# Last layer norm, logits and routing as one pipeline over eight chunks; expert lists from token counts

**Trace summary.** The page is one execution under the profiler, slowest core; times in us unless marked ns, Lnnn a source line. Parts: engine busy times, 40 slices in busy tenths (PEclk is TensorE's granted clock), DMA queues, the critical chain, the costliest instruction groups (busy, mean ns, idle before and its releaser), DMA issues. The chain is left out here.

```text
span 3354.2 us, 51792 instructions
## 1 busy us (share of the span) xinstructions
PE 2916.2 (87%) x17808; PEld 2289.8 (68%) x17808; DVE 1888.4 (56%) x3213; ACT 1567.7 (47%) x2889; POOL 646.2 (19%) x649
## 2 busy tenths in 40 slices
PE   5699999869669999789999999999999999763384
PEld 4544444358547777578888888888888888662253
DVE  5388888451377777755555545555455554547521
ACT  5257777744169999733333333333333333221010
POOL 2412222100310000022222222222222222100264
PEclk9889999979689999889999999999999999855555
DMA  4865553000100000000000000000000000022366
GB/s 150 225 89 78 78 78 53 5 15 0 33 20 0 0 0 0 10 11 10 9 9 9 9 9 9 9 1 9 9 9 9 9 9 8 3 94 68 76 145 127
DMA packets 149182, 125.64 MB, mean 37 GB/s; under 512 B 16848, under 2 KB 134128, under 8 KB 148528
## 3 DMA queue, kind: packets, MB, share of 16 engines
q1 hardware_dynamic: 140640, 109.46, 14.9%
q0 software_dynamic: 8448, 14.99, 2.5%
HBM read 82.55 MB, written 46.06 MB: 38 GB/s over the span
## 5 line engine op out<-in xcount | busy, mean ns | idle before, releaser
L744 DVE TENSOR_REDUCE score_pm<-score_SM 128x1 f32<-128x512 f32 (+3 forms) x608 | 364.2, 655 | 124.0 <-PE score_SM L613 72.9
L1399 POOL TENSOR_TENSOR lin_o2sum<-lin_o2sum,lin_o 128x512 f32<-128x512 f32 x128 | 165.4, 1292 | 1047.2 <-ACT lin_o L1435 1047.2
L704 ACT ACTIVATE score_PR<-score_SE 128x512 f32<-128x512 f32 (+1 forms) x640 | 309.8, 557 | 106.5 <-PE score_SE L638 103.0
L1614 DVE SCALAR_TENSOR_TENSOR lin_go<-lin_gT,lin_O 128x512 f32<-128x512 f32 x128 | 87.9, 687 | 477.4 <-ACT lin_o L1435 477.4
L1470 PE MATMUL lin_PJ<-C_XH,lin_WH 128*128 128x512 f32 x1032 | 342.1, 412 | 13.1 <-DVE lin_WL L1574 13.1
L1470 PE MATMUL lin_PJ<-C_XL,lin_WH 128*128 128x512 f32 x1032 | 320.2, 391 | 0.0
L1470 PE MATMUL lin_PJ<-C_XH,lin_WL 128*128 128x512 f32 x1032 | 319.6, 391 | 0.0
L1631 DVE TENSOR_TENSOR lin_acc<-lin_OUT,lin_acc 128x512 f32<-128x512 f32 x256 | 176.9, 691 | 140.4 <-PE lin_OUT L1505 138.9
L610 PE MATMUL score_SM<-score_KR,score_QR 96*128 96x512 bf16 (+3 forms) x768 | 230.3, 341 | 27.6 <-DMA score_V<-v_rows 25.3
L1418 ACT ACTIVATE lin_qT<-lin_PJ 128x512 f32<-128x512 f32 x129 | 76.9, 596 | 378.5 <-PE lin_PJ L1470 378.5
L1241 DVE TENSOR_TENSOR experts_h<-experts_sq,experts_CW 128x512 f32<-128x512 f32 x256 | 176.0, 688 | 93.1 <-ACT experts_sq L1155 92.9
(11 more groups left out here) (332 smaller groups left out, 6679.2 us busy)
## 6 DMA issues: line engine op xcount, KB each, us to landing
score_QR<-q_parts SPq DMA_DIRECT2D x96, 128.0 KB
score_KR<-k_parts SPq DMA_DIRECT2D x96, 128.0 KB
kept_GU<-L_ffn_gate_up_proj SPq DMA_DIRECT2D x48, 192.0 KB
v_rows<-qkv_vt SPq DMA_DIRECT2D x32, 256.0 KB, 2.6
score_V<-v_rows SPq DMA_DIRECT2D x16, 512.0 KB
C_w<-L_attn_w_qkv SPq DMA_DIRECT2D x51, 128.0 KB, 2.2
q_parts<-qkv_parts SPq DMA_DIRECT2D x16, 384.0 KB, 2.7
k_parts<-qkv_parts SPq DMA_DIRECT2D x16, 384.0 KB, 2.6
```

The lines of the kernel that those rows point to most:

```text
L704: nc.scalar.activation(PR[:, st % BUFS, h, 0:width], SE[:, e % RING, 0:width], ACT.Exp, scale=SCALE)\
L744: nc.vector.tensor_reduce(pm[:, n % 2, h0:h0 + nh, t, k0 // CHUNK], SM[:, count % RING, 0:nh * nk].rearrange("p (h k) -> p h k", h=nh), AX ...
```

**Old kernel.**

- measured time, median of 3: 3350.36 us (3346.89 to 3351.26)
- the profiled execution's own time: 3355.95 us
- its span: 3354.2 us
- PE busy: 2916.2 us (87%)
- DVE busy: 1888.4 us (56%)
- ACT busy: 1567.7 us (47%)
- POOL busy: 646.2 us (19%)
- granted TensorE clock, mean: 0.894

**Task.**

```python
x = x + _L1_attn_ref(_layernorm(x), ...)
# last layer, on _layernorm(x):
logits = x @ gate_weight.T                                   # 4096 x 128
logits = jnp.where(old_to_new[None, :] == -1, -jnp.inf, logits)   # 48 of 128 are kept
probs = jax.nn.softmax(logits, axis=-1)
top_v, top_i = jax.lax.top_k(probs, 8)
top_v = top_v / jnp.sum(top_v, axis=-1, keepdims=True)
sel_new = old_to_new[top_i]
flat_e = sel_new.reshape(-1)
oh = (flat_e[:, None] == jnp.arange(E)[None, :]).astype(jnp.int32)
pos = jnp.sum(jnp.cumsum(oh, axis=0) * oh, axis=-1) - 1      # place in the expert's list
valid = pos < CAP                                            # only the first 96 tokens
xb = zeros.at[flat_e, pos_c].set(x[tok])
h = jax.nn.silu(g) * u                                       # g, u: xb through gate_up_proj
out = jnp.einsum('eci,ehi->ech', h, down_proj)
final = zeros.at[tok].add(y * w[:, None])
```

**Modification.** The layer norm, logits and router phases become one phase, `ranking_phase`, which works on chunk g in software-pipelined steps: lines, transposes and high and low halves in step g, logits and top eight in step g+1, the places of the tokens in the experts' lists in step g+2, comparisons in g+3, scaled comparisons in g+4, and the products that fill the lists in g+5. The gate's columns are first reduced to the 48 kept ones by a matmul with a zero-one matrix, and a penalty is added by a matmul. The place of a token in an expert's list is a count: matmuls with a matrix of eighths and a triangular one add up the selections of earlier tokens. The place is split in a high and a low part, each is compared with constants (A and B), and 24 matmuls a chunk put the token's numbers at these places in SL. The exponentials are taken of the 48 logits less their maximum. The stores of the lines and of the weights come in chunks, behind the store of X and the blanks in the order of the sync engine.

```diff
-def kept_router_phase(nc, a, X, lg, known, ident, identb, rows, out, odd, idx):
...
+def ranking_phase(nc, raw, o2n, X, ident, rows, out, odd, idx):
...
+    RUNS = 4
+    RT, RC = TILES // RUNS, CHUNKS // RUNS
+    HI, LO = CAP // 8, 8
+    EG = KEPT // 8
+    COLS = TPC * KEPT
+    ROUND = 1.5 * 2 ** 23
+    TAKEN = -3.0e38
...
+            sp.dma_start(o2n[0], o2n[1]).then_inc(o_loaded, 16)
+            sp.dma_start(raw[0], raw[1]).then_inc(g_loaded, 16)
             sp.dma_start(out[0:T, :].rearrange("(t p) n -> p t n", p=P), X[:]).then_inc(stored, 16)
...
+            for i in range(STEPS):
+                g = now(i, 0)
+                if g is not None:
+                    sp.wait_ge(lines_ready, g + 1)
+                    sp.dma_start(rows[g * CHUNK:(g + 1) * CHUNK, 0:D].rearrange("(t p) n -> p t n", p=P),
+                                 lines[:, g % 2]).then_inc((stored0, stored1)[g % 2], 16)
+                g = now(i, 4)
+                if g is not None:
+                    sp.wait_ge(pool_w, g + 1)
+                    sp.dma_start(rows[g * CHUNK:(g + 1) * CHUNK, D:ROW].rearrange("(t p) n -> p t n", p=P),
+                                 w[:, tiles_of(g), :]).then_inc(stored, 16)
+            sp.wait_ge(stored0, 16 * (CHUNKS // 2))
+            sp.wait_ge(stored1, 16 * (CHUNKS // 2))
+            sp.wait_ge(stored, 16 * (5 + CHUNKS))
...
+            for i in range(STEPS):
+                g = now(i, 2)
+                if g is not None:
+                    pool.wait_ge(dve_sel, g + 1)
+                    nc.gpsimd.tensor_tensor(tally[:, 0], sel[:, g % 2, 0, :], sel[:, g % 2, 1, :], ALU.add)\
+                        .then_inc(pool_tally, 1)
+                    nc.gpsimd.tensor_tensor(tally[:, 1], sel[:, g % 2, 2, :], sel[:, g % 2, 3, :], ALU.add)\
+                        .then_inc(pool_tally, 1)
+                    pool.wait_ge(act_ex, g + 1)
+                    if g >= 3:
+                        pool.wait_ge(dve_total, g - 2)
+                    nc.gpsimd.tensor_tensor(es[:, g % 3], ex[:, g % 2], sel[:, g % 2], ALU.mult).then_inc(pool_es, 1)
+                    pool.wait_ge(pool_tally, 3 * g + 2)
+                    nc.gpsimd.tensor_tensor(tally[:, 2], tally[:, 0], tally[:, 1], ALU.add).then_inc(pool_tally, 1)
+                    pool.wait_ge(pool_tally, 3 * g + 3)
+                    if g >= 1:
+                        pool.wait_ge(pool_before, g)
+                        pool.wait_ge(pe_pos, g)
+                    nc.gpsimd.tensor_tensor(before[:, (g + 1) % 2], before[:, g % 2], tally[:, 2], ALU.add)\
+                        .then_inc(pool_before, 1)
+                g = now(i, 4)
+                if g is not None:
+                    pool.wait_ge(dve_share, g + 1)
+                    nc.gpsimd.tensor_tensor(w[:, tiles_of(g), :], es[:, g % 3],
+                                            total[:, g % 2].to_broadcast([P, TPC, KEPT]), ALU.mult).then_inc(pool_w, 1)
+                    pool.wait_ge(dve_b, g + 1)
+                    if g >= 3:
+                        pool.wait_ge(pe_slots, g - 2)
+                    nos = tile_no[:, tiles_of(g), :].rearrange("p (o t) e -> p o (t e)", o=1)
+                    nc.gpsimd.tensor_tensor(BB[:, g % 3, LO:2 * LO], B[:, g % 2], nos.to_broadcast([P, LO, COLS]),
+                                            ALU.mult).then_inc(pool_bt, 1)
+                g = now(i, 2)
+                if g is not None:
+                    pool.wait_ge(dve_u, g + 1)
+                    if g >= 1:
+                        pool.wait_ge(pool_hi, g)
+                    nc.gpsimd.tensor_scalar(t2[:], u[:, g % 2], 0.5625, ROUND, ALU.subtract, ALU.add)\
+                        .then_inc(pool_round, 1)
+                    pool.wait_ge(pool_round, g + 1)
+                    if g >= 2:
+                        pool.wait_ge(dve_a, g - 1)
+                    nc.gpsimd.tensor_scalar(hi[:, g % 2], t2[:], ROUND, None, ALU.subtract).then_inc(pool_hi, 1)
+                    pool.wait_ge(pool_hi, g + 1)
+                    if g >= 2:
+                        pool.wait_ge(dve_b, g - 1)
+                    nc.gpsimd.tensor_tensor(lo[:, g % 2], u[:, g % 2], hi[:, g % 2], ALU.subtract).then_inc(pool_lo, 1)
...
+            for i in range(STEPS):
+                g = now(i, 0)
+                if g is not None:
+                    pe.wait_ge(lines_ready, g + 1)
+                    if g >= 1:
+                        pe.wait_ge(low_ready, g)
+                    for k in range(KD):
+                        for j in range(TPC):
+                            ins = nc.tensor.transpose(tr[:, k, j * P:(j + 1) * P], lines[:, g % 2, j, k * P:(k + 1) * P],
+                                                      ident[:])
+                    ins.then_inc(transposed, 1)
+                g = now(i, 1)
+                if g is not None:
+                    pe.wait_ge(low_ready, g + 1)
+                    if g >= 2:
+                        pe.wait_ge(dve_left, g - 1)
+                        pe.wait_ge(act_ex, g - 1)
                     b = g % 2
-                    if g >= 2:
-                        pe.wait_ge(act_s, g - 1)
+                    nc.tensor.matmul(LG[:, b, 0:COLS], ones[0:1, :], pen[:].to_broadcast([1, TPC, KEPT]),
+                                     start=True, stop=False, skip_group_check=True)
                     for t in range(TPC):
-                        nc.tensor.transpose(WT[:, b, t * P:(t + 1) * P], left[:, g * TPC + t, :], ident[:])
-                        ins = nc.tensor.transpose(ST[:, b, t * P:(t + 1) * P], sel[:, g * TPC + t, :], identb[:])
-                    ins.then_inc(pe_t, 1)
-                if g >= 1:
-                    q, b = g - 1, (g - 1) % 2
-                    pe.wait_ge(act_s, q + 1)
-                    if q >= 1:
-                        pe.wait_ge(dve_wn, q)
+                        n = 0
+                        for x, W in ((XH, GH), (XL, GH), (XH, GL)):
+                            for k in range(KD):
+                                ins = nc.tensor.matmul(LG[:, b, t * KEPT:(t + 1) * KEPT], x[:, b, k, t * P:(t + 1) * P],
+                                                       W[:, k, :], start=False, stop=(n == 3 * KD - 1),
+                                                       skip_group_check=True)
+                                n += 1
+                    ins.then_inc(pe_lg, 1)
+                g = now(i, 2)
+                if g is not None:
+                    pe.wait_ge(dve_sel, g + 1)
+                    if g >= 1:
+                        pe.wait_ge(pool_before, g)
+                        pe.wait_ge(dve_u, g)
+                    b = g % 2
+                    prior = before[:, b].rearrange("p (o e) -> p o e", o=1).to_broadcast([P, TPC, KEPT])
+                    nc.tensor.matmul(POS[:, 0:COLS], eighths[:], prior, start=True, stop=False, skip_group_check=True)
+                    for j in range(TPC - 1):
+                        here = sel[:, b, j:j + 1, :].to_broadcast([P, TPC - 1 - j, KEPT])
+                        nc.tensor.matmul(POS[:, (j + 1) * KEPT:COLS], eighths[:], here, start=False, stop=False,
+                                         skip_group_check=True)
+                    nc.tensor.matmul(POS[:, 0:COLS], below[:], sel[:, b], start=False, stop=True, skip_group_check=True)\
+                        .then_inc(pe_pos, 1)
+                g = now(i, 5)
+                if g is not None:
+                    pe.wait_ge(dve_a, g + 1)
+                    pe.wait_ge(act_bp, g + 1)
+                    pe.wait_ge(pool_bt, g + 1)
                     for t in range(TPC):
-                        ins = nc.tensor.matmul(WN[:, t, 0:KEPT], wT[:, b, t * P:(t + 1) * P], perm[:],
-                                               start=True, stop=True)
-                    ins.then_inc(pe_wn, 1)
-                    if q >= HCH:
-                        c = q - HCH
-                        if c >= 2:
-                            pe.wait_ge(dve_sn, c - 1)
-                        nc.tensor.matmul(SN[:, c % 2, :], permb[:, KEPT:3 * KEPT], sT[:, c, :],
-                                         start=True, stop=False)
-                        nc.tensor.matmul(SN[:, c % 2, :], permb[:, 0:2 * KEPT], sT[:, q, :],
-                                         start=False, stop=True).then_inc(pe_sn, 1)
-            pe.wait_ge(early_ready, 1)
-            nc.tensor.matmul(LT[0:KEPT, 0:CAP], ident[0:2 * KEPT, KEPT:2 * KEPT], early[:], start=True, stop=True)\
-                .then_inc(pe_later, 1)
-            pe.wait_ge(list_ready, 1)
-            nc.tensor.transpose(LT[:, 0:KEPT], first[:], ident[0:KEPT, 0:KEPT]).then_inc(pe_lt, 1)
+                        for m in range(EG):
+                            at = t * KEPT + m * 8
+                            ins = nc.tensor.matmul(SL[:, m // 4, m % 4 * P:(m % 4 + 1) * P], A[:, g % 3, t * EG + m].rearrange("p a e -> p (a e)"),
```

(270 more changed lines are left out.)

118 lines of the change are left out of this document (50 added, 68 removed).

**Effect.** Change in run time: -1.7%.

The changed kernel takes 3291.42 us (median of 4 runs, 3289.38 to 3292.41) where the kernel before takes 3350.06 us: the ratio is 0.9825, with a 95% interval of 0.9809 to 0.9840, or 58.6 us less. Beside the last experiments it was 3290.46 against 3351.95 us, ratio 0.9822 (0.9802 to 0.9842). The kernel before itself repeats at two levels about 8 us apart (3340.5 to 3343.7 and 3349.2 to 3354.7 us; five of seven executions lay at the lower one on the chip of the first four experiments, where the changed kernel was not timed, and one of seven on the chip of the last two), so the 58.6 us count from the upper level.

A forecast was written before the change was run, and what follows sets the result against it. One pipeline bounded by its slowest cycle, VectorE's work then ScalarE's: start 36, two short steps 18, five full 65, drain 30, table 6, so 155 us in place of 216, 61 saved; 3290 us, range 3265 to 3315.

The forecast's parts named there:

- Serial stretch ahead of the loop: Last layer norm's start to finished index table: 216 us, all on the path that sets the end; expert loop untouched.
- The start held up by stores: Pipeline start: first lines' stores queue behind 8.4 MB of output and blanks; third chunk waits until about 36 us.
- Full steps of 13.5 us: Pipeline's full steps: VectorE's work, then 5.5 to 6 us mostly waiting for ScalarE; 13.5 us each, five take 65.
- twenty comparisons: VectorE in a full step: twenty comparisons of 192 elements, say 4 us together.
- TensorE was hidden as forecast: Full steps of the pipeline: TensorE's work stays hidden behind the slowest cycle.
- function-table loads: ScalarE in the full steps: two function-table loads every second step, within its 5.5 to 6 us.
- GpSimd's product hidden: Full steps: GpSimd's product of 1,536 elements costs about 3.9 us and stays hidden.
- Drain of 30 us and a table of 6: Pipeline's end: last chunk through comparisons, GpSimd and products 30 us, then the final table 6 us.
- The sum: Whole stretch to the index table: 155 us in place of 216, 61 us saved.
- two short steps: Pipeline after the held-up start, before the five full steps: two short steps add 18 us.
- The other side: Pipeline: GpSimd and VectorE slow each other, a step exceeds 21 us, total about 3360 us; slower given 0.03.

The follow-up runs named there:

- the last experiments: Changed kernel with lines stored ahead of X and blanks, 3275.86 us, and the changed kernel once more, 3290.46 us, beside the kernel before on one chip, 3351.95 us.
- the first four experiments: Kernel before with one round per search: 3282.21 us; changed kernel without list building: 3250.53, with eight line buffers: 3273.16, with tile numbers' product on ScalarE: 3274.98.

**Why the prediction was right, and where a step of it was not.**

The kernel went from 3350.06 to 3291.42 us because the routing of the last layer, between the end of the linear attention layer and the finished index table, fell from 216.6 to 151.0 us. The expert loop behind it kept its 211 us, so all of it reached the end. Two runs split the 65.6 us into three parts; the third is what they leave:

| part | us | from |
|---|---|---|
| 22 of the 24 rounds of maxima, gone | -60.7 | old kernel with one round in each search: stretch 144.8, of which 11.1 us were a faster TensorE clock in other work |
| the new list building | +36.6 | changed kernel with it left out: 114.4 in place of 151.0 |
| everything else: layer norm, logits, selection, counting, reordering | -41.5 | remainder: (216.6 - 60.7) - 114.4 |

So the main cause is twofold: the new list building costs 24 us less than the rounds that it replaces (60.7 - 36.6), and all the rest of the routing became 41.5 us shorter. The second part is both less work and overlap, and no run separates them. VectorE's busy time tells something of it: with one round in each search it is 82.5 us in the old kernel's stretch, without the lists 49.1 in the new one's, 33.4 less. The passes over all 4,096 logits and the 24.9 us of reordering after the selection are gone. Its idle time fell by the other 8.1 us (155.9 - 82.5 = 73.4 against 114.4 - 49.1 = 65.3), although 19 us of waiting for a store came in. The clearest overlap is that of the logits: VectorE waited 36.0 us for them before and 0.5 us after, and not because they became quicker, since 24 matmuls a chunk take 5.1 us in either kernel (a pair starts every 0.43 us with 128 columns and with 48, at a granted clock of 0.50). That the old kernel without its rounds takes 60.0 us less, about as much as the whole change, is a coincidence of the other two parts.

**Serial stretch ahead of the loop.** The prediction said that every microsecond of this stretch is on the path that sets the end. Right: 65.6 us there became 63.5 us of the profiled span. The 2.1 us between them are 2.5 that arose before the stretch, less 0.4 in the loop.

**The start held up by stores.** It said that the third chunk would wait until about 36 us for the store of the first lines, queued behind 8.4 MB. ScalarE's wait ended 37.7 us into the stretch (2966.10 - 2928.41) and lasted 20.7 us. With the lines stored ahead of the 8.4 MB, still in two buffers, the kernel took 3275.86 us and the stretch 135.3 us; with eight buffers and the order unchanged also 135.3. So it is the order of the stores together with the reuse of the buffers, and either cure gives back 15 to 16 us of the stretch. The delay began at the issue: SyncE was issuing the largest store of blanks from 2941.40 to 2957.62 us and the first lines' store from 2957.66.

**Full steps of 13.5 us.** The prediction summed VectorE's 7.7 us and a wait of 5.5 to 6 us for ScalarE to 13.5 us a step (five of these are 67.5 us; its sum has 65). Over-sized. The five full steps, from the fourth chunk's low halves to the end of the seventh chunk's selection, took 51.7 us (2986.49 to 3038.2), 10.3 each. The cycle was the one that was named, but its wait was sized too long: VectorE's was 4.7, 5.2, 4.7 and 1.5 us between the steps and none in the last, 16.1 us in place of 27.5 to 30. VectorE itself was busy for 35.6 us where 38.5 were counted: twenty comparisons take 2.5 us when nothing blocks them, a start every 0.12 us, not 4, but 6.9 us of blocked comparisons, told below, stand in the 35.6. TensorE was hidden as forecast, though only just: it is busy for 46.8 of the 51.7 us. The function-table loads were rightly counted, at 1.28 us each and two in two steps:

```profile
2971.82 1.28 ACT L1987 ACT_TABLE_LOAD   x1 [2.73 <-DVE rank_left L2088]
2973.12 0.88 ACT L1987 ACTIVATE rank_ex<-rank_LG,rank_ntop 128x48 f32<-128x48 f32 x4
```

The next activation starts 1.30 us after the load starts. At the other switch the load starts at 2981.13, 0.02 us after the exponentials end. The Trainium skill, ScalarE: Activation LUTs, section "What ACT_TABLE_LOAD costs", gives the same 1.28 us for the load; the further 1.38 us of drain that it adds for every switch do not appear here, and the measurement decides.

**GpSimd's product hidden.** This is the step that failed. The prediction priced the product of 1,536 elements at 3.9 us and called it hidden. It takes 3.08 us, and while it runs VectorE's comparisons on bf16 tiles in SBUF stand still. One chunk late in the pipeline:

```profile
3031.00 3.95 DVE L2057 TENSOR_SCALAR rank_A<-rank_hi 128x192 bf16<-128x192 bf16 x5
...
3031.44 3.08 POOL L1838 TENSOR_TENSOR rank_BB<-rank_B,rank_tile_no 128x1536 bf16<-128x1536 bf16 x1
```

Five comparisons, 0.12 us apart when free, last 3.95 us, and the one that was blocked is booked as busy, not as waiting, so the view of waits does not show it. With the product on ScalarE the kernel took 3274.98 us and the stretch 136.0 us; the comparisons for A fell from 30.2 to 15.6 us. The Trainium skill, SBUF — State Buffer, section "Who interferes with whom", says that VectorE in a mode using two ports and GpSimd exclude each other for a whole instruction, whoever starts first; the 3.13 us of a comparison that otherwise takes 0.20 agree with that, though no view here tells the mode of a comparison. The low halves, which read PSUM, keep 1.23 us even beside the product (2996.88 us, the product running from 2996.34 to 2999.43).

**Drain of 30 us and a table of 6.** The drain, from the end of the full steps to the first operation of the table, took 35.4 us (3038.2 to 3073.6): its groups of twelve comparisons took 5.56, 5.56 and 4.72 us. That is 11.3 us over the 1.5 us that each takes unblocked, more than the 5.4 us by which the drain exceeded the forecast. The table took 5.8.

**The sum.** Forecast for the stretch: start, two short steps, five full ones, drain and table, 36 + 18 + 65 + 30 + 6 = 155 us, so 3290 us. Measured: 40.7 us until the second chunk's low halves, 17.4 for two short steps, 51.7, 35.4 and 5.8, together 151.0. The errors are +4.7 at the start, -0.6 in the short steps, -13.3 in the full ones (against the 65), +5.4 in the drain and -0.2 in the table, -4.0 together. The time came to within 1.4 us of the forecast because these errors cancelled in large part, and because the medians differ by 58.6 us where the stretch fell by 65.6. Both are luck; the reasons deserve less than that.

**The other side.** A slower kernel was tied to GpSimd and VectorE slowing each other until a step takes 21 us. The mechanism is real; its size is 15 us for the whole stretch, and the longest step, from one low half to the next, was 12.5 us.

**What to carry to other kernels.**

When serial phases become one pipeline, price it by its slowest cycle, and then ask of each helper engine not only who waits for it but whose instructions it can hold up; a VectorE operation that lasts as long as a GpSimd one beside it is the sign. Put small stores whose buffers are reused ahead of large ones that nobody waits for: here 15 us for a change of order. To split the gain of a large change, leave the old part out of the old kernel and the new part out of the new one; what the two runs leave over is a remainder, and whether it is less work or more overlap has to be asked of the busy times.

**What the runs showed of the hardware beyond that.**

TensorE's granted clock in the same work differs between executions. After about 40 us in which it was nearly idle (busy 0.88 us of 42 in the old kernel with one round, 0.92 of the same 42 in the old kernel itself), it was granted 0.91 of full speed (nearly all at the 2.4 GHz level) in the next 12 us of the first, and 0.50 (the 1.2 GHz level) for 25 us in the second, and the same matmuls and copies took 13.8 and 24.9 us. What decides between them was not tried. At 0.50, matmuls on 48 columns started no closer together than those on 128, one pair every 0.43 us. In the expert loop the clock was 0.50 before and after the change, with PE busy for 137.8 of 211 us and 136.9 of 201.
